# Fused attention and int4 feed-forward layer on eight cores: half of each weight block dequantised by VectorE, buffers loaded a block ahead

### Which function is being tuned?

```python
def dequant(q, scale):                       # q: int32 0..15, groups of 16 inputs share a scale
    return (q.astype(f32) / 7.5 - 1.0) * jnp.repeat(scale, 16, axis=1)

def linear(x, q, scale, bias, la, lb):       # six of these, D = 1024, rank R = 32
    return x @ dequant(q, scale).T + bias + (x @ la.T) @ lb.T

def attn(x):                                 # causal, one head of 1024
    return softmax(mask(x @ Wq @ (x @ Wk).T) / 32) @ (x @ Wv) @ Wo

def ffn(h):
    for blk in range(3):
        y = gelu(layernorm(linear(h, 2 * blk)))
        h = linear(y, 2 * blk + 1) + h
    return h

x = x + layernorm(attn(layernorm(x)))
x = x + layernorm(ffn(layernorm(x)))         # x is 8 x 4096 x 1024
```

### What does the change do?

Four parts. (1) GpSimd dequantises only the first half of each weight block, still in two passes but as (q - 7.5) * scale; VectorE does the second half in one pass, just before it adds the low-rank product, and that addition multiplies by 1/7.5. The int32 halves, the results and VectorE's scales now have two buffers each (GpSimd's scales one), and the loads of block k+1 are issued when VectorE has finished block k-1. (2) Blocks are prepared every second step, not every 15/8 steps, so the last one falls in step 142 instead of 136. (3) The rows of Wo are centred once at the start: VectorE sums each 128x1024 block, and ScalarE subtracts the mean as it casts; all of Wo is now loaded beside Wv, before the first product ends. (4) The attention output has then no mean to subtract, and ScalarE's pass that scaled the 128x1024 row is gone: VectorE multiplies and adds the residual in the pass that it had.

```diff
@@ -99,7 +99,7 @@
     PS0 = NK - 2 * NL * NJ
-    prep_at = {PS0 + 15 * q // 8: q for q in range(NL * NJ)}
+    prep_at = {PS0 + 2 * q: q for q in range(NL * NJ)}
...
@@ -267,15 +269,17 @@
...
         RK = [RK0] + [EO(nc.sbuf_tensor("RK%d" % c, [128, 8192], BF16)) for c in range(1, NG - 1)]
-        hTbA, hTbB, qwt, tw0, tw1, sct, wst0, wst1, RK7 = views(
+        hTbA, hTbB, qa, qb, fa, fb, scb, wst0, wst1, RK7 = views(
             [("hTbA", 4096, BF16), ("hTbB", 4096, BF16)],
-            [("qwt", 1024, I32), ("tw0", 512, F32), ("tw1", 512, F32), ("sct", 1024, F32), ("wst0", 1024, BF16), ("wst1", 1024, BF16)],
+            [("qa", 1024, I32), ("qb", 1024, I32)],
+            [("fa", 1024, F32), ("fb", 1024, F32), ("scb", 1024, F32), ("wst0", 1024, BF16), ("wst1", 1024, BF16)],
             [("RK7", 8192, BF16)])
         RK.append(RK7)
-        yA, loA, xtA, MM = views([("yA", 4096, F32)], [("loA", 4096, BF16), ("xtA", 2048, F32)],
+        yA, loA, xtA, osum, MM = views([("yA", 4096, F32)], [("loA", 4096, BF16), ("xtA", 2048, F32)],
+                                 [("osum", 1024, F32)],
                                  [("MM", 8192, BF16)])
         woh, wvo, wpad, hTfB, rsA, SR = views(
-            [("woh", 2048, F32)],
+            [("woh", 4096, F32)],
             [("wvo", 8192, BF16), ("wpad", 512, F32)],
...
@@ -287,12 +291,11 @@
...
-        lab, tw2, qS, maskn, rsum, mx, xtD = views(
-            [("lab", 1536, BF16), ("tw2", 512, F32), ("qS", 1024, BF16), ("maskn", 128, BF16),
+        lab, sca, qS, maskn, rsum, mx, xtD = views(
+            [("lab", 1536, BF16), ("sca", 512, F32), ("qS", 1024, BF16), ("maskn", 128, BF16),
              ("rsum", 8 * NJ, F32), ("mx", 2 * NJ, F32)],
...
         wbf = (wst0, wst1)
-        TW = (tw0, tw1, tw2)
         W = [RK[NG - 2 - l] for l in range(NL)]
...
@@ -369,22 +372,18 @@
...
                         q.wait_ge(a_wc, 2 * j - 6)
-                    q.dma_start(out=sl(woh, j % 4, 512), in_=wo_h[j * 128:(j + 1) * 128, 0:512]).then_inc(d_wh[j % 4], 16)
-                for j in range(NJ):
-                    q.wait_ge(a_wc, 2 * (4 + j // 2) + 1)
-                    q.dma_start(out=sl(wst, j, 512), in_=wo_h[j * 128:(j + 1) * 128, 512:1024]).then_inc(
-                        d_wr[j], 16)
+                    q.dma_start(out=sl(woh, j % 4, 1024), in_=wo_h[j * 128:(j + 1) * 128, :]).then_inc(d_wh[j % 4], 16)
...
                     q.wait_ge(v_xn, k + 4)
-                    q.wait_ge(a_wc, 24 if k < 4 else 24 + k - 3)
+                    q.wait_ge(a_wc, 16 if k < 4 else 16 + k - 3)
                     q.dma_start(out=sl(wst, k % 4, 1024), in_=(wqT_h, wkT_h)[k % 2][(k // 2) * 128:(k // 2 + 1) * 128, :]
...
                         q.dma_start(out=tcol[:], in_=tcol_h).then_inc(d_cols, 16)
-                q.wait_ge(a_wc, 40)
+                q.wait_ge(a_wc, 32)
                 for b in range(3):
...
@@ -484,13 +483,14 @@
...
                     l, j = layer(k), k % NJ
-                    g.dma_start(out=sl(qwt, h, 512), in_=qwT_h[l, j * 128:(j + 1) * 128, h * 512:(h + 1) * 512]
-                                ).then_inc(d_qw[h], 16)
+                    g.dma_start(out=sl((qa, qb)[h], k % 2, 512), in_=qwT_h[l, j * 128:(j + 1) * 128, h * 512:(h + 1) * 512]
+                                ).then_inc((d_qa, d_qb)[h][k % 2], 16)
...
                     l, j = layer(k), k % NJ
-                    g.dma_start(out=sl(sct, h, 512), in_=scT_h[l, j * 8:(j + 1) * 8, h * 512:(h + 1) * 512]
-                                .unsqueeze(1).broadcast_to([8, 16, 512])).then_inc(d_sc[h], 16)
+                    g.dma_start(out=(sl(scb, k % 2, 512) if h else sca[:]),
+                                in_=scT_h[l, j * 8:(j + 1) * 8, h * 512:(h + 1) * 512]
+                                .unsqueeze(1).broadcast_to([8, 16, 512])).then_inc(d_sb[k % 2] if h else d_sa, 16)
...
@@ -505,36 +505,34 @@
...
                 g.wait_ge(p_av, final[NS - 2] + 1)
-                for h in range(2):
-                    load_q(0, h)
-                    load_s(0, h)
+                load_q(0, 0)
+                load_s(0, 0)
+                load_q(0, 1)
+                load_s(0, 1)
                 load_lab(0)
                 load_lab(1)
+                load_q(1, 0)
+                load_q(1, 1)
+                load_s(1, 1)
                 for k in range(NL * NJ):
-                    for h in range(2):
-
-                        u = 2 * k + h
-                        th = TW[u % 3][:]
-                        if u >= 3:
-                            k3, h3 = divmod(u - 3, 2)
-                            if not centred(k3):
-                                g.wait_ge(v_pq, pq_lw[k3, h3] + 1)
-                            elif h3:
-                                g.wait_ge(v_ws, k3 + 1)
-                            else:
-                                g.wait_ge(v_cen, ncen[k3] + 1)
-                        g.wait_ge(d_qw[h], 16 * (k + 1))
-                        g.tensor_scalar(out=th, in0=sl(qwt, h, 512), scalar1=1.0 / 7.5, scalar2=-1.0, op0=ALU.mult,
-                                        op1=ALU.add).then_inc(g_tw, 1)
-                        if k and h and k <= STORED:
+                    th = sl(fa, k % 2, 512)
+                    g.wait_ge(d_qa[k % 2], 16 * (k // 2 + 1))
+                    g.tensor_scalar(out=th, in0=sl(qa, k % 2, 512), scalar1=-7.5, scalar2=None,
+                                    op0=ALU.add).then_inc(g_tw, 1)
+                    g.wait_ge(d_sa, 16 * (k + 1))
+                    g.wait_ge(g_tw, 2 * k + 1)
+                    g.tensor_tensor(out=th, in0=th, in1=sca[:], op=ALU.mult).then_inc(g_tw, 1)
+                    if k + 1 < NL * NJ:
+                        g.wait_ge(g_tw, 2 * k + 2)
+                        load_s(k + 1, 0)
+                    if k:
+                        g.wait_ge(v_ws, k)
+                        if k + 1 < NL * NJ:
+                            load_q(k + 1, 0)
+                            load_q(k + 1, 1)
+                            load_s(k + 1, 1)
+                        if k <= STORED:
                             store_w(k - 1)
-                        g.wait_ge(d_sc[h], 16 * (k + 1))
-                        g.wait_ge(g_tw, 2 * u + 1)
-                        g.tensor_tensor(out=th, in0=th, in1=sl(sct, h, 512), op=ALU.mult).then_inc(g_tw, 1)
-                        if k + 1 < NL * NJ:
-                            load_q(k + 1, h)
-                            g.wait_ge(g_tw, 2 * u + 2)
-                            load_s(k + 1, h)
                     if k and k % NJ == 0 and k // NJ + 1 < NL:
...
@@ -619,7 +617,6 @@
...
-                t.wait_ge(a_wc, 24)
                 for m in range(NJ):
...
@@ -633,7 +630,7 @@
...
                     if tt == TM:
-                        t.wait_ge(a_wc, 40)
+                        t.wait_ge(a_wc, 32)
                         product(WQT, WKT, pq_m)
...
@@ -900,9 +897,16 @@
...
+                for j in range(NJ):
+                    v.wait_ge(d_wh[j % 4], 16 * (j // 4 + 1))
+                    if j:
+                        v.wait_ge(v_om, j)
+                    v.tensor_scalar(out=osum[:], in0=sl(woh, j % 4, 1024), scalar1=-1.0 / 1024.0, scalar2=0.0,
+                                    op0=ALU.mult, op1=ALU.add, accum_out=omean[:, j:j + 1]).then_inc(v_om, 1)
                 for o in range(16):
...
                     v.wait_ge(p_wv, o + 1)
+                    v.wait_ge(a_wc, 16)
                     v.tensor_copy(out=wvo[:, m * 1024 + h * 512:m * 1024 + (h + 1) * 512],
...
@@ -990,10 +994,10 @@
...
                         x2 = sl(xr, n % 2, 1024)
-                        v.wait_ge(a_lnb, n + 1)
+                        v.wait_ge(a_rs1, n + 1)
                         v.wait_ge(d_xr[n % 2], 16 * (n // 2 + 1))
-                        v.scalar_tensor_tensor(out=x2, in0=sl(xr, 2 + n % 2, 1024), scalar=col(mr1, n), in1=x2,
-                                               op0=ALU.subtract, op1=ALU.add).then_inc(v_x2, 1)
+                        v.scalar_tensor_tensor(out=x2, in0=sl(xr, 2 + n % 2, 1024), scalar=col(rs1, n), in1=x2,
+                                               op0=ALU.mult, op1=ALU.add).then_inc(v_x2, 1)
                         v.wait_ge(v_x2, n + 1)
...
@@ -1023,13 +1027,21 @@
...
                         k = prep_at[s]
+                        v.wait_ge(d_qb[k % 2], 16 * (k // 2 + 1))
+                        v.wait_ge(d_sb[k % 2], 16 * (k // 2 + 1))
+                        v.scalar_tensor_tensor(out=sl(fb, k % 2, 512), in0=sl(qb, k % 2, 512), scalar=7.5,
+                                               in1=sl(scb, k % 2, 512), op0=ALU.subtract, op1=ALU.mult
+                                               ).then_inc(v_q, 1)
                         for h in range(2):
                             u = pq_lw[k, h]
-                            th = TW[(2 * k + h) % 3][:]
-                            v.wait_ge(g_tw, 4 * k + 2 * h + 2)
```

(45 more changed lines are left out.)

### What does the profiler show before the change?

One profiled execution on the slowest core, in us unless ns is written; L12 is line 12 of the kernel. 1 busy time (PEld: TensorE's weight loads), 2 busy tenths in 40 slices (PEclk: granted clock), 3 DMA queues, 4 the chain that ended last, 5 costly groups with the idle time before them and its releaser, 6 DMA issues.

```text
span 1680.3 us, 29109 instructions; the slowest of 8 cores (1670.5 to 1680.3 us)
## 1 busy us (share of the span) xinstructions
PE 1583.6 (94%) x8816; PEld 767.2 (46%) x8816; DVE 997.7 (59%) x1817; ACT 820.0 (49%) x1405; POOL 603.6 (36%) x692
## 2 busy tenths in 40 slices
PE   5999999999988999989998999999999999999997
PEld 2454455555544444444443444444444444444444
DVE  1775634456665666757775653953666643954648
ACT  4571404535542443524477554554554554644545
POOL 0000000005686786876512353043341443143440
PEclk9999999999999999999999999999999999999999
DMA  8693300215775775664545200420006000240004
GB/s 252 177 270 82 87 1 14 76 51 154 221 194 168 207 225 145 191 182 149 167 159 170 99 26 1 134 93 0 26 26 201 1 26 0 77 150 1 26 17 160
DMA packets 66630, 185.16 MB, mean 110 GB/s; under 512 B 14640, under 2 KB 15024, under 8 KB 66480
## 3 DMA queue, kind: packets, MB, share of 16 engines
q1 hardware_dynamic: 37296, 108.66, 20.1%
q0 software_dynamic: 24576, 57.87, 12.8%
q10 hardware_dynamic: 4608, 16.78, 3.5%
HBM read 136.17 MB, written 48.23 MB: 110 GB/s over the span
## 4 chain that ended last, share of the span: by engine, by line
PE 60%; DMA 11%; DVE 11%; issue 8%; POOL 5%; ACT 3%; DVEq 1%; SPq 0%; POOLq 0%; ACTq 0%
PE PQf L799 11%; DMA sct<-scT 7%; PE AV L717 6%; PE PQf L820 6%; PE AV L645 6%; PE AV L799 6%; PE AV L680 4%; PE PQf L680 3%; POOL tw L533 3%; PE AV L820 3%; PE AV L775 2%; PE PQf L670 2%; PE AV L670 2%; DVE xr L1080 2%; DMA qwt<-qwT 2%
## 5 line engine op out<-in xcount | busy, mean ns | idle before, releaser
L717 PE MATMUL AV<-RK,ptr 128*128 128x512 bf16 x1056 | 253.9, 382 | 2.3 <-ACT xr L1283 2.2
L558 POOL TENSOR_TENSOR gTA<-yA 128x512 bf16<-128x512 f32 x96 | 101.6, 1062 | 351.4 <-ACT yA L1241 351.4
L1275 ACT COPY ptr<-PT 128x512 bf16<-128x512 bf16 (+3 forms) x144 | 78.8, 547 | 255.4 <-PE PT L706 255.4
L487 POOL DMA_DIRECT2D qwt<-qwT x96 | 58.5, 609 | 391.8 <-PE AV L717 391.8
L558 POOL TENSOR_TENSOR gTB<-xr 128x512 bf16<-128x512 f32 x96 | 122.0, 1282 | 95.8 <-DVE xr L1071 90.9
L533 POOL TENSOR_TENSOR tw<-tw,sct 128x512 f32<-128x512 f32 x96 | 127.8, 1332 | 45.4 <-DMA sct<-scT 36.7
L717 PEld LDWEIGHTS AV<-RK,ptr 128*128 128x128 bf16 x1056 | 98.0, 99 | 96.7 <-issue 6.9
L1071 DVE TENSOR_SCALAR xr<-PQf,b1c 128x512 f32<-128x512 f32 x64 | 47.5, 742 | 132.9 <-PE PQf L799 132.9
L680 PE MATMUL PQf<-RK,qT 128*128 128x512 bf16 (+3 forms) x528 | 120.6, 372 | 4.9 <-DVE SR L977 3.9
L680 PE MATMUL AV<-RK,qT 128*128 128x512 bf16 (+3 forms) x528 | 120.0, 370 | 2.2 <-DVE SR L977 1.9
L799 PE MATMUL PQf<-hTbA,RK 128*128 128x512 bf16 x512 | 121.2, 382 | 0.0
(11 more groups left out here) (199 smaller groups left out, 3016.9 us busy)
## 6 DMA issues: line engine op xcount, KB each, us to landing
qwt<-qwT POOLq DMA_DIRECT2D x96, 256.0 KB, 4.3
sct<-scT POOLq DMA_DIRECT2D x96, 256.0 KB, 5.4
xr<-x ACTq DMA_DIRECT2D x32, 512.0 KB, 6.1
xr<-x SPq DMA_DIRECT2D x32, 512.0 KB, 4.8
x2s<-xr SPq DMA_DIRECT2D x32, 512.0 KB, 3.5
h0s<-x2nT SPq DMA_DIRECT2D x32, 256.0 KB, 4.6
xtD<-x2s SPq DMA_DIRECT2D x16, 512.0 KB, 5.2
out<-hTfA SPq DMA_DIRECT2D x16, 512.0 KB, 5.3
```

The costliest lines, as they stand in the source:

```text
L558: g.tensor_tensor(out=sl(gT[e], m, 512), in0=ya, in1=ya, op=ALU.mult).then_inc(g_sq, 1)
L717: mm = t.matmul(AV1[:, h * 512:(h + 1) * 512], lhsT=ptr[:, (k % 2) * 512 + b * 128:(k % 2) * 512 + (b + 1) * 128], rhs=val(c, b, h), start ...
L1275: a.copy(out=ptr[:, (k % 2) * 512:(k % 2) * 512 + w * 128], in_=PT[y % 2][:, 0:w * 128]).then_inc(a_pt, 1)
```

### How long did it take before?

| what | value |
|---|---|
| device time, median of 3 runs | 1678.27 us (1672.9 to 1816.09) |
| the profiled execution's own time | 1681.86 us |
| span of its slowest core, 1 (all cores: 1670.5 to 1680.3) | 1680.3 us |
| granted TensorE clock, mean of the cores | 0.987 to 0.993 |
| TensorE matmul busy | 1583.6 us (94%) |
| VectorE busy | 997.7 us (59%) |
| ScalarE busy | 820.0 us (49%) |
| GpSimd busy | 603.6 us (36%) |
| chain that ended last, by engine | PE 60%, DMA 11%, DVE 11%, issue 8%, POOL 5%, ACT 3% |

### What was predicted before the run?

The prediction took TensorE to bound the kernel, starved in preparation by VectorE's waits for GpSimd. Its sum: 1678.3 - 18 (idle time) - 6 (clock) + 4 (start-up) = 1658 us, range 1638 to 1677.

### Did it help?

The edit cost 1.9% of the run time.

The changed kernel took 1714.26 us (median of 4 runs, 1705.95 to 1773.96); the kernel before, in all its runs beside it, 1679.31 us. The ratio is 1.0194, with a 95% interval of 1.0166 to 1.0221: 1.9% slower. In one run of each kernel (1773.96 and 1816.09 us) the chip was in a slower state, in which the cores of a die show a lower clock; the medians and spreads count these runs, every ratio leaves such runs out, so a ratio is not exactly the quotient of two medians. The profiled execution took 1705.95 us; its slowest core, 6, spans 1704.4 us.

A forecast was written before the change was run, and what follows sets the result against it.

The forecast's parts named there:

- where the kernel is bound: Whole kernel: TensorE bounds it; in preparation it idles 32.6 of 444 us, behind VectorE's waits for GpSimd's second pass.
- loads a whole block ahead: GpSimd's loads in preparation: with two buffers they would be issued a block early, ending nearly all VectorE waiting.
- VectorE's 49.8 us of waiting: Preparation, kernel before: VectorE waits this long for GpSimd's second pass, holding up the next score eviction; nearly all would go.
- half the passes gone from GpSimd: Preparation: fewer GpSimd passes, with two buffers and earlier loads, would remove nearly all 49.8 us of VectorE's waiting.
- 18 us of idle time and 6 us of clock: Preparation: the gains counted on TensorE, out of 32.6 us idle and up to 12 us from the clock.
- The rival: Preparation: VectorE becomes the bound, its extra 36 us straight onto the path, 1694 us; no separate chance given.
- The price of VectorE's passes: Preparation: 48 more VectorE passes at 747 ns, about 36 us, raising its busy share from 66% to about 79%.
- start-up: Before the first product ends: loading, summing and casting all of Wo, and later x loads, cost about 4 us more.

### Why was the prediction wrong?

The prediction was 1658 us with a range of 1638 to 1677, 1.2% faster; the kernel took 1714.26 us, 1.9% slower (ratio 1.0194, 1.0166 to 1.0221).

**The main cause.** In the changed kernel the rate at which blocks of feed-forward weights are prepared is set by a loop on GpSimd's queue: issue the load of the int32 weights, wait for it to land, make two passes, issue the next load. Preparation (from the first to the last low-rank product on TensorE) took 466.0 us, 9.9 us for each of 47 intervals, where the kernel before took 432.9 us, 9.2 us each. Three measurements show the cause. With GpSimd's loads issued ahead of its passes, and not one operation taken out, the kernel took 1682.11 us, ratio 1.0004. With the loads where they were but GpSimd's first pass written as two operations, which took 0.61 us where the single one took 1.49, it took 1684.3 us, ratio 1.0013; each of the two by itself brings the time back to that of the kernel before. With 36.7 us more work on VectorE the ratio was 1.0192, as without it (1.0194).

**Right in part: where the kernel is bound.** The prediction said that in preparation TensorE starves behind VectorE, which waits for GpSimd, whose loads are issued too late. The measurements above bear out that GpSimd's queue and its loads decide the time of the changed kernel. In the kernel before, late loads were only about half of GpSimd's waiting: in 444 us of preparation GpSimd waited 51.5 us for loads and 54.4 us for VectorE to free a buffer.

**Wrong: "loads a whole block ahead", so that nearly all of VectorE's 49.8 us of waiting go.** This is the step that failed. Two buffers were taken for a block of lead. But the load of block k+1 stands in GpSimd's queue behind the passes of block k, and the next pass in the queue is the one that needs it. So the landing of the int32 weights (median 5.2 us) and the passes never overlap. GpSimd waits 137.4 us for them, and VectorE waits 58.2 us for its scales, which are issued in the same place. The lead has to be read from the order of the issuing engine's queue, not from the number of buffers. The Trainium skill (Trainium Kernel Development and Optimization, Best Practices) advises double buffers so that transfers overlap compute; here the buffers were doubled and GpSimd still waited 43 times, 137.4 us in all, because the queue order allowed no overlap.

**Wrong: half the passes gone from GpSimd is a gain.** Its busy time did fall, from 316.1 to 249.8 us in the 444 us, but a block took longer. In the kernel before, GpSimd worked on one half of a block while the load of the other was landing: in the turn read out, a load issued at 571.29 us was read at 577.35 us, with only 0.31 us of waiting just before. Taking one half away took that overlap away as well. And the pass that stayed took 1487 ns where it had taken 631 ns (medians): one subtraction in place of a multiplication and an addition. The prediction priced VectorE's new pass and put nothing down for this one. The Trainium skill (GPSIMD Engine Reference, 3.1 Elementwise) gives about 1.8 cycles an element at best, 769 ns for 512 elements; the form with two operations took 614 and 631 ns (medians), the form with one nearly twice the page's figure, so here the measurement decides.

**Wrong: the 18 us of idle time and 6 us of clock won.** TensorE's idle time in the 444 us rose from 32.6 to 42.9 us, and the clock fell from 0.97, 0.97 and 0.98 to 0.94, 0.94 and 0.98 in the three stretches. No run isolates what the clock cost by itself.

**The rival was named, but not by its mechanism.** The prediction gave 1694 us for the case that 36 us of added VectorE work go straight onto the path. The kernel was slower still, at 1714.26 us, and not for that reason: a second pass of that size on VectorE cost nothing that the interval shows. The price of VectorE's passes was about right, 39.5 us in all (822 ns each in the mean, where 747 were assumed).

**Missed: the spacing.** Blocks are prepared every second step of the attention pipeline in place of every 15/8 steps, and that had no term in the sum. With the new spacing alone, the kernel before took 1663.72 us, ratio 0.9893 (0.9865 to 0.9920): the stretch between preparation and the feed-forward part shrank from 45.0 to 35.7 us, and preparation from 432.9 to 425.6 us. In the changed kernel, putting the old spacing back moved the ratio from 1.0194 to 1.0245. So the rest of the change cost about 2.4% at the old spacing and 3.0% at the new one (1.0194 / 0.9893), and the spacing hid part of that. Why preparation became 7 us shorter with blocks further apart was not predicted, and no run here says why.

**Wrong in sign, and small: start-up.** 4 us of loss were forecast for the centring of Wo. TensorE's waits for the casts did grow, from 17.6 to 19.9 us, but the first product with the values starts at 52.1 us (53.0 before), and the first low-rank product comes 2.2 us earlier. The x loads were issued 2.9 us later. Which part of the change gained the time, no run shows.

**What stays open.** With loads first and two operations together the changed kernel took 1670.54 us, ratio 0.9930, and was still no better than the kernel before with the new spacing alone (0.9893). Preparation was 431.4 against 425.6 us, the feed-forward part 787.8 against 785.5. In that kernel GpSimd waited 142.1 us for VectorE to finish a block before it issued loads, and 34.8 us for its single buffer of scales. These waits and VectorE's added work are candidates; they were not tried apart.

### What carries over to other kernels?

A load is ahead by what stands between its issue and its first use in the queue of the engine that issues it. If an engine issues the next load behind a pass and then waits for that load, a second buffer buys nothing; put the issue ahead of the pass, and add up landing, passes and issues as one loop before changing any of them. When such a loop sets the pace, work on a neighbour counts for little (36.7 us more on VectorE made preparation 5.6 us longer), while 0.87 us in each of 47 turns of the loop, 41 us, was worth 31 us of preparation. Try how far apart the turns are asked for by itself as well; here it was worth 1.1% in the kernel before and 0.5% in the changed one.

### What was not expected of the hardware?

On GpSimd, int32 to float32 over 128x512, one addition of a constant took 1487 ns (median of 48), while a multiplication and an addition in one instruction took 631 ns in the kernel before and 614 ns as times 1.0, minus 7.5, in the place of the single one (medians). What in the single form makes it slow, the runs do not show.
